# Constant multiplications into an unread bank before each extraction and each pair of heads

**Profiler page.** One profiled execution on the slowest core, in us unless ns is written; L12 is line 12 of the kernel. 1 busy time (PEld: TensorE's weight loads), 2 busy tenths in 40 slices (PEclk: granted clock), 3 DMA queues, 4 the chain that ended last, 5 costly groups with the idle time before them and its releaser, 6 DMA issues.

```text
span 813.2 us, 10685 instructions
## 1 busy us (share of the span) xinstructions
PE 550.0 (68%) x3692; PEld 421.8 (52%) x3692; DVE 310.9 (38%) x1105; ACT 222.2 (27%) x708; POOL 124.3 (15%) x157
## 2 busy tenths in 40 slices
PE   2968687514497862998899347979956755566545
PEld 1735355303386661898889335959944311133323
DVE  6288467998944242011111045643344300010001
ACT  1363655635613310333343121412223000000000
POOL 0041826764810004000000300000000000000000
PEclk9969978655556955899999757955555777877787
DMA  8300000010000196788998110000000499999993
GB/s 207 109 0 1 1 1 1 1 26 6 0 1 0 32 427 181 203 245 221 260 244 240 48 32 1 1 0 0 0 2 0 158 428 428 427 421 422 415 422 150
DMA packets 54522, 117.17 MB, mean 144 GB/s; under 512 B 7484, under 2 KB 36696, under 8 KB 50392
## 3 DMA queue, kind: packets, MB, share of 16 engines
q1 hardware_dynamic: 53592, 115.18, 40.5%
q0 software_dynamic: 896, 1.58, 0.6%
HBM read 111.04 MB, written 5.71 MB: 144 GB/s over the span
## 4 chain that ended last, share of the span: by engine, by line
PE 45%; DMA 20%; DVE 15%; ACT 8%; issue 5%; SPq 4%; POOL 2%; DVEq 0%; POOLq 0%; ACTq 0%
PE bank L602 40%; DMA arena<-in_fc 13%; DMA OT<-expert_rows 6%; ACT arena L1100 3%; PE bank L945 2%; DVE arena L1400 2%; ACT L L1107 1%; POOL expert_rows L589 1%; DVE arena L1476 1%; POOL L L595 1%; DVE L L1676 1%; PE bank L609 1%; PE bank L836 1%; SPq L518 1%; PE bank L690 1%
## 5 line engine op out<-in xcount | busy, mean ns | idle before, releaser
L602 PE MATMUL bank<-arena,L 128*32 128x192 f32 x768 | 50.8, 446 | 36.3 <-DMA arena<-in_fc 36.3
L602 PE MATMUL bank<-arena,v 128*32 128x384 f32 x384 | 44.9, 634 | 34.4 <-DMA arena<-in_fc 34.4
L1211 ACT ACTIVATE OT<-bank,b1c 128x128 f32<-128x128 f32 x138 | 40.6, 365 | 99.9 <-PE bank L602 99.9
L602 PEld LDWEIGHTS bank<-arena,L 128*32 128x32 f32 x768 | 31.6, 151 | 55.2 <-DMA arena<-in_fc 39.1
L602 PEld LDWEIGHTS bank<-arena,v 128*32 128x32 f32 x384 | 14.3, 139 | 65.4 <-DMA arena<-in_fc 38.6
L602 PE MATMUL bank<-arena,qf 64*128 64x257 f32 (+1 forms) x144 | 36.0, 503 | 15.0 <-ACT qf L1055 8.4
L602 PE MATMUL bank<-v,L 96*128 96x257 f32 x96 | 38.8, 552 | 8.9 <-DVE L L1676 8.9
L602 PE MATMUL bank<-xT,wq 96*128 96x128 f32 (+5 forms) x224 | 42.4, 352 | 1.3 <-ACT xT L1055 0.8
L1620 DVE COPY OT<-bank 96x256 f32<-96x256 f32 x23 | 9.7, 421 | 87.4 <-PE bank L836 87.4
L602 PEld LDWEIGHTS bank<-xT,wq 96*128 96x128 f32 (+1 forms) x224 | 36.9, 220 | 7.8 <-issue 2.4
L602 PE MATMUL bank<-PT,v 128*64 128x128 f32 x192 | 20.2, 344 | 30.7 <-ACT PT L1055 30.7
(11 more groups left out here) (316 smaller groups left out, 1107.7 us busy)
## 6 DMA issues: line engine op xcount, KB each, us to landing
arena<-in_fc SPq DMA_DIRECT2D x64, 1152.0 KB, 11.5
v<-in_w1e SPq DMA_DIRECT2D x12, 576.0 KB, 4.8
w2e<-in_w2e SPq DMA_DIRECT2D x12, 576.0 KB, 5.5
L<-in_w1e SPq DMA_DIRECT2D x11, 576.0 KB, 4.8
neg<-in_w2e SPq DMA_DIRECT2D x11, 576.0 KB, 5.9
expert_rows<-hb SPq DMA_DIRECT2D x1, 2208.0 KB, 13.1
OT<-expert_rows SPq DMA_DIRECT2D x23, 96.0 KB, 5.1
expert_out<-neg SPq DMA_DIRECT2D x23, 96.0 KB, 2.5
```

What stands on the lines that cost most here:

```text
L602: return nc.tensor.matmul(o, l, r, start=start, stop=stop, **kw)
L1211: nc.scalar.activation(hT[n % 2][:, m, :], bank[:, 2 * (n % 2) + m // 3, (m % 3) * P:(m % 3 + 1) * P], ACT.Gelu, bias=b1c[:, n, m:m + 1]). ...
```

**Timings so far.**

- median of 3 runs: 817.64 us
- profiled execution, own time: 815.07 us
- its span: 813.2 us
- mean granted TensorE clock: 0.743
- busy: TensorE, VectorE, ScalarE, GpSimd: 550.0, 310.9, 222.2, 124.3 us

**Task.**

```python
q, k, v = (to_heads(q), to_heads(k), to_heads(v))
dots = jnp.einsum('bhid,bhjd->bhij', q, k) * scale[None, :, None, None]
se = dots.mean(axis=1, keepdims=True)
...
top_k = int(n * 0.75)
_, idx = jax.lax.top_k(dots, top_k)
...
dots = jnp.where(keep, dots, neg_inf) + se
attn = jax.nn.softmax(dots, axis=-1)
out = jnp.einsum('bhij,bhjd->bhid', attn, v)
out = out.transpose(0, 2, 1, 3).reshape(b, n, h * dh)
return out @ w_out + b_out
```

**Change tried.** A helper issues a number of multiplications of the bf16 identity with 512 columns of bf16 constants. They write bank 0 in front of and within the extraction of tiles 0 to 2, and banks 4 and 3 in that of tile 3; each such bank is overwritten from its start before it is read again. Each extraction has 8 + 5 x 4 = 28 of them, 112 in all. The wait for the last mean scores now stands ahead of the first extraction.

```diff
@@ -601,6 +601,10 @@
+            def stay_busy(n, b):
+                for _ in range(n):
+                    mm(bank[:, b, :], identb, cstb[:, 0:512])
+
@@ -718,8 +722,10 @@
             def extract(t):
+                stay_busy(8, 0 if t < 3 else 4)
                 turn(t, 0)
                 for c in range(1, GR):
+                    stay_busy(4, 0 if t < 3 else 3)
                     turn(t, c)
                     attend(t, c - 1)
                 turn_class(t)
@@ -787,9 +793,9 @@
             class_scores()
             prepare(3)
             pe.wait_ge(s_lc, 2)
+            pe.wait_ge(s_se, 4)
             extract(0)
             extract(1)
-            pe.wait_ge(s_se, 4)
             class_out()
             extract(2)
             pe.wait_ge(s_ot, 3)
```

**Effect.** Change in run time: +0.90%.

The kernel with the change takes 824.72 us (median of 4 runs, 823.20 to 825.34), the kernel before 817.53 us beside it: ratio 1.0090, 95% interval 1.0073 to 1.0108, so 7.2 us slower. The profiled execution took 824.70 us (span 822.9). The mean granted clock rose from 0.743 to 0.765, and the kernel became slower all the same.

The account below looks back on a forecast made before the run. VectorE and ScalarE were to pace tiles 0 and 1, TensorE to set the end from the class output on. Terms 3 - 1.3 - 3.1 + 7 - 1.5 = +4 us, taken as +3, gave 820.5 us, range 814 to 826.

Parts of the forecast that it names:

- the repayment of 4.4 us: Class part of tile 2 and the three projections: the higher clock was to give back 1.3 and 3.1 us.
- Tiles 0 and 1 cost nothing: Extractions of tiles 0 and 1: fillers mostly fill TensorE's idle time; slack takes a start held by about 1 us.
- The class output is unchanged: Class output, after a 10 us wait: nothing added inside, TensorE busy at a granted 0.50, so expected unchanged.
- The better case named as a risk: Class output: tile 1's fillers keep the clock up, about 9 us instead of 17.9, total about 811; no separate chance.
- Tile 2 delays the rest by 3 us: Tile 2, before the third turn: 16 fillers take about 5.5 us, slack takes back half, leaving +3.
- The higher clock then repays 1.3 us in the class part and 3.1 in the projections: End of tile 2: class part from 2.93 to 1.60 us; three projections from 9.04 us to three times 1.95.
- 28 fillers of 0.25 us in tile 3 add 7: Tile 3, already at a granted 1.00 with TensorE busy 8.46 of 9 us: fillers add +7, gain nothing.
- The last projections, now entered at full clock, give 1.5 back: Last projections, after tile 3: entering at full clock may give back 1.5 us.
- the step from 4.1 down to 3: Whole sum: +4 us, nearer +2 if a filler costs less than estimated, so +3 was taken.

**Why the prediction was right in its range, and where its sum failed.**

The forecast was 820.5 us in a range of 814 to 826; measured 824.72. The direction was right, the size 7.2 us instead of 3. That the range held is in part luck: the repayment of 4.4 us that the sum counted on did not come, and an overestimate in tile 3 covered a third of it.

The main cause of the outcome: the fillers, the added constant multiplications, stand in front of work that TensorE has to do at once, at two places where it sets the end. In tile 2 they delay the turning of the third pair of heads and with it the exponentials of tile 3, which ScalarE takes behind its copy of that turn (+3.47 us at the end of the tile); in tile 3 they lengthen a stretch in which TensorE had hardly a gap and already ran at full clock (+5.56 us). Only 1.20 us comes back behind them. With fillers in tile 2 alone the trace is 3.44 us longer in this region, in tile 3 alone 4.37; the sum, 7.81, is the 7.83 us of the whole change. Point by point:

- *Tiles 0 and 1 cost nothing, their rounds being paced by VectorE and ScalarE.* Right. From the last score multiplications ahead of tile 0 to the class output the kernel takes 83.54 us with all fillers and 83.51 without.
- *The class output is unchanged.* Right: 17.9 us at a granted 0.50. The better case named as a risk, tile 1 carrying full clock into it, did not come: between lie waits of 3.46 and 9.52 us. Even with 34 fillers in the second wait, where the block began at full clock, it kept it for 5.1 of 14.1 us.
- *Tile 2 delays the rest by 3 us: 16 fillers of 5.5 us ahead of the third turn, of which the slack between VectorE and ScalarE takes back half.* The size is near, 3.47, but the reason for the half was another. The eight fillers in front took 3.39 us at half clock and the next eight 1.87. Of these 5.26 us the third turn's copy was late by 3.77, because the turns and products between them ran sooner at the higher clock (4.48 us with 1.87 of fillers in it, against 4.10 without); ScalarE was waiting for TensorE at that copy, 1.40 us, and before 1.50. The last pair of heads gave 0.30 more.
- *The higher clock then repays 1.3 us in the class part and 3.1 in the projections.* This is the step that failed. Both took as long as before, 2.93 and 9.06 us. I took the clock reached during the extraction as the clock behind it, but TensorE waits 2.60 us for ScalarE's last copy, and no filler stands in that wait; the stretch behind ran at 0.54. With fillers put into the kernel before, only in the three waits around the end of tile 2 (2.00, 2.54 and 0.91 us), the class part took 1.60 us and the projections 6.12, and the kernel 810.01 us against 817.49. So the gain exists, and the change's placing misses it. Which of the three waits matters most was not separated. The same wait was in the trace before (2.54 us ahead of the last pair of heads), and the class part behind it was slow there too.
- *28 fillers of 0.25 us in tile 3 add 7.* Too high: a filler takes 0.216 us at full clock, 28 make 6.0, and the tile got longer by 5.56. Of the 0.5 us between, 0.25 is a wait for ScalarE that was there before.
- *The last projections, now entered at full clock, give 1.5 back.* The size is near, and by luck: they went from 5.89 to 4.26 us, and the router logits behind them from 3.02 to 3.45, so 1.20 is left. But they were entered at full clock before too; there the granted clock was 0.88 in their first microsecond and 0.50 in the next, and after the change it stayed at 1.00 for all of them. They took 4.26 us also where no filler stood in tile 3, with fillers only in the waits of tile 2 or only ahead of the class output. Why the clock stays up there is not shown.

The terms gave 3 - 1.3 - 3.1 + 7 - 1.5 = 4.1 us, taken as 3 because a filler might be cheaper; measured they are 3.47 + 0 + 0 + 5.56 - 1.20 = 7.83. The missing repayment of 4.4 us, against an overestimate of about 1.4 in tile 3 and small terms, is what separates that sum from the trace; the step from 4.1 down to 3 adds 1.1.

On waits the Trainium skill, "TensorE: Matmul & The Clock Gate", section "HAM oscillation — how this bites in real kernels", describes how a wait of TensorE, there for DMA and longer than the ones here, brings its clock back to half, so that the work behind starts slow. The traces show the same behind shorter waits: behind the one of 2.60 us the granted clock was 0.54, and with the waits in tile 2 filled it was 1.00.

What stays open: fillers in tiles 0 and 1 alone timed at 812.44 and 815.54 us beside 817.49 and 818.18, the first with an interval of 0.9808 to 0.9990, while the trace shows no change there. Single runs at 801.12 and 798.50 us may be runs in which the second attention, 300 us later, got another clock, as in the traced execution with 34 fillers ahead of the class output (67.2 us instead of 83.4); no trace of such a run shows it. Whether fillers make that more frequent was not settled.

**What to carry to other kernels.**

Filler work for the clock belongs into waits, sized to end before the wait does; ahead of work that is ready, where TensorE sets the end, it costs up to its full time, twice as much at half clock. Before counting on a higher clock, look for the last wait between the filler and the block that should profit: here a granted 0.99 ahead of that wait was 0.54 behind it. Even a block that starts at full clock can lose it: the class output kept it for 5.1 of 14.1 us. And a higher mean clock is no gain by itself; here it rose from 0.743 to 0.765 while the kernel lost 7.2 us.

**What the runs showed of the hardware.**

- TensorE busy without a gap did not win full clock with 12-column multiplications, nor keep it for long: 17.88 of 17.90 us busy at a granted 0.50, and, entered at 1.00, down to 0.50 after 5.1 us. The Trainium skill, "TensorE: Matmul & The Clock Gate", section "What's actually happening", says the clock follows how busy the engine has been of late. In these two stretches the profile's busy time does not go with the clock, and the measurement decides.
- The clock of a part can differ between executions and move the total by more than most changes do: with the same instructions there, the second attention took 83.3 to 83.4 us in five traced executions, 86.5 and 86.6 in two and 67.2 in one. Differences of a few microseconds were therefore read between fixed points of the traces, which repeat to 0.02 us (63.63 and 63.65; 74.20 and 74.19), and not from the totals alone.
